# Two attention stages with three-part bfloat16 operands: operands split feature-major and put together per head by DMAs, outputs turned by VectorE, heads written out

**Profiler page.** The page is one execution under the profiler, slowest core; times in us unless marked ns, Lnnn a source line. Parts: engine busy times, 40 slices in busy tenths (PEclk is TensorE's granted clock), DMA queues, the critical chain, the costliest instruction groups (busy, mean ns, idle before and its releaser), DMA issues.

```text
span 2532.1 us, 74597 instructions
## 1 busy us (share of the span) xinstructions
PE 2112.7 (83%) x31244; PEld 1349.4 (53%) x31244; DVE 1609.6 (64%) x2255; ACT 1089.2 (43%) x1967; POOL 36.3 (1%) x20
## 2 busy tenths in 40 slices
PE   2189888889867999799999976898898898896496
PEld 1056666666544666555444453555555555553396
DVE  5977667667655555422214377787687687684797
ACT  2336555556551222211100031576576676676142
POOL 0000000000000000000220000000000000000000
PEclk8589999999987999899999996899999999998698
DMA  2000000000010111200000001000000000000000
GB/s 113 0 2 4 3 3 3 3 3 3 3 65 2 64 52 65 75 0 0 0 1 0 1 1 42 2 3 3 3 3 3 3 3 3 3 3 2 1 0 34
DMA packets 6544, 36.67 MB, mean 14 GB/s; under 512 B 2032, under 2 KB 2544, under 8 KB 5360
## 3 DMA queue, kind: packets, MB, share of 16 engines
q1 hardware_dynamic: 6256, 32.09, 3.5%
HBM read 29.99 MB, written 2.10 MB: 13 GB/s over the span
## 4 chain that ended last, share of the span: by engine, by line
PE 72%; DVE 20%; issue 5%; ACT 2%; DVEq 1%; DMA 0%; ACTq 0%; SPq 0%
PE ps L419 13%; PE ps L441 10%; PE ps L456 10%; DVE mxp L1289 9%; PE ps L569 4%; PE ps L591 4%; PE ps L880 3%; PE ps L624 3%; PE ps L763 2%; PE ps L665 2%; PE ps L700 2%; PE ps L411 2%; PE ps L674 2%; PE ps L407 2%; PE ps L632 2%
## 5 line engine op out<-in xcount | busy, mean ns | idle before, releaser
L971 ACT ACTIVATE arena<-ps 128x512 f32<-128x512 f32 x1472 | 803.4, 569 | 564.5 <-PE ps L441 393.8
L1289 DVE TENSOR_REDUCE mxp<-ps 128x1 f32<-128x1024 f32 (+4 forms) x896 | 823.3, 954 | 84.1 <-PE ps L419 41.0
L441 PE MATMUL ps<-arena 99*32 99x512 bf16 (+3 forms) x5888 | 627.9, 375 | 49.7 <-issue 39.1
L456 PE MATMUL ps<-arena 128*32 128x128 f32 x11008 | 618.2, 277 | 8.9 <-issue 8.7
L419 PE MATMUL ps<-arena 97*32 97x512 bf16 (+4 forms) x6656 | 486.8, 352 | 75.4 <-DVE mxp L1289 63.7
L456 PEld LDWEIGHTS ps<-arena 128*32 128x32 f32 x11008 | 330.7, 110 | 158.3 <-issue 18.2
L419 PEld LDWEIGHTS ps<-arena 97*32 97x32 bf16 x6656 | 161.1, 97 | 230.2 <-DVE mxp L1289 154.1
L441 PEld LDWEIGHTS ps<-arena 99*32 99x32 bf16 x5888 | 193.0, 96 | 109.6 <-issue 49.2
L1284 DVE COPY arena<-ps 99x1024 bf16<-99x1024 bf16 x64 | 41.0, 641 | 149.6 <-PE ps L407 149.6
L407 PE MATMUL ps<-identb,arena 128*99 128x128 bf16 x464 | 59.1, 279 | 87.8 <-DVE t L1274 66.4
L407 PEld LDWEIGHTS ps<-identb,arena 128*99 (+1 forms) x464 | 47.1, 157 | 110.1 <-DVE t L1274 66.7
(11 more groups left out here) (231 smaller groups left out, 2276.6 us busy)
## 6 DMA issues: line engine op xcount, KB each, us to landing
arena<-in_mask SPq DMA_DIRECT2D x16, 800.5 KB, 4.3
arena<-in_w_lin SPq DMA_DIRECT2D x1, 4096.0 KB, 12.5
arena<-in_w_ff SPq DMA_DIRECT2D x1, 2304.0 KB, 8.8
X<-in_x SPq DMA_DIRECT2D x1, 2048.0 KB, 8.4
out_x<-X SPq DMA_DIRECT2D x1, 2048.0 KB, 6.3
ctxT<-in_ctxT SPq DMA_DIRECT2D x1, 1664.0 KB, 8.7
wx<-in_wx SPq DMA_DIRECT2D x2, 768.0 KB, 10.1
ctxT<-in_w SPq DMA_DIRECT2D x1, 1024.0 KB, 5.1
```

What stands on the lines that cost most here:

```text
L441: last = pe.matmul(o[G * g:G * g + G, lo:QC], B["KT"][b][0:KROWS, P * j + G * g:P * j + G * g + G], B["QT"][b][0:KROWS, c * QC + lo:c * QC ...
L456: last = pe.matmul(o[32 * g:32 * g + 32, 0:P], B["V"][b][:, j, :], B["Pr"][u % 4][:, P * g:P * g + P], start=j == 0, stop=j == A["last"][4 ...
L971: act.activation(B["Pr"][u % 4][:, lo:QC], SU[u % 2][:, lo:QC], ACT.Exp).then_inc(pr, 1)
L1289: last = dve.tensor_reduce(mxp[:, t, a0 // 1024:a0 // 1024 + 1], o[:, 0:w], AX.X, ALU.max)
```

**Starting point.**

| what | before |
|---|---|
| median of 3 runs | 2532.64 us (2530.61 to 2535.12) |
| the profiled execution: its time, its span | 2533.92 us, 2532.1 us |
| mean granted TensorE clock | 0.915 of full speed |
| TensorE busy | 2112.7 us (83%) |
| VectorE busy | 1609.6 us (64%) |
| ScalarE busy | 1089.2 us (43%) |
| chain that ended last, by engine | PE 72%, DVE 20%, issue 5%, ACT 2% |

**Task.**

```python
# L0_attn, after q and k were normalised, rotated and scaled: causal, 2048 keys, 4 key heads
scores = jnp.einsum('bhqd,bhkd->bhqk', q, k) * scale
scores = jnp.where(causal, scores, jnp.finfo(scores.dtype).min)
attn = jax.nn.softmax(scores, axis=-1)
y = jnp.einsum('bhqk,bhkd->bhqd', attn, v)
...
# L1_xattn: 1601 keys, 16 key heads
q = _split_heads(hidden_states @ q_w.T + q_b)
k = _split_heads(context @ k_w.T + k_b)
v = _split_heads(context @ v_w.T + v_b)
scores = jnp.einsum('bhqd,bhkd->bhqk', q, k) / jnp.sqrt(jnp.float32(HD))
scores = jnp.where(mask, -jnp.inf, scores)
probs = jax.nn.softmax(scores, axis=-1)
ctx = jnp.einsum('bhqk,bhkd->bhqd', probs, v)
```

**Patch.** The plan keeps only the maxima as woven work, spread over all units but the last ten. Q and K of all heads are split once: in the causal attention token-major and then transposed for all heads together, in the other straight from feature-major projections. Per head, the SyncE queue issues six DMAs for the queries and six for the keys, 16 rows each, from SBUF to SBUF, into one of three buffer pairs, and four small DMAs that bring the maxima, turned by a VectorE block transpose, into their rows. Its order is: the maxima of head h; then a wait for the last scores of head h; then the twelve operand DMAs of head h+3; then the maxima of head h+1. The product with V accumulates a whole head in one bank, which VectorE turns by a block transpose. The heads are no longer a loop. Constant rows are filled by GpSimd.

```diff
-KPITCH = 100
+NB = 3
...
+    hi_u = n_units - 10
+    share = np.cumsum([0] + [QC - lo + 64 for _, _, lo in units[:hi_u]])
     cost = np.cumsum([0] + [w + 64 for _, _, w in maxima])
...
+    for m in range(n_max):
+        after[int(np.searchsorted(share, cost[m] * share[-1] / cost[-1], side="right")) - 1].append(m)
...
+            def load_queries(A, h):
+                done = A["ld_op"][h % NB]
+                for n, (row, times) in enumerate(((0, 3), (48, 2), (80, 1))):
+                    src = FQ[n][DH * (h % 8):DH * (h % 8) + DH, h // 8, :]
+                    for i in range(times):
+                        sp_.dma_start(QT[h % NB][row + DH * i:row + DH * i + DH, :], src).then_inc(done, 16)
+            def load_keys(A, h, parts, width):
+                for i, n in enumerate((0, 1, 2, 0, 1, 0)):
+                    sp_.dma_start(KT[h % NB][DH * i:DH * i + DH, 0:width], parts[n]).then_inc(A["ld_op"][h % NB], 16)
+            def load_maxima(A, h):
+                sp_.wait_ge(A["nm"], h + 1)
+                q = QT[h % NB][96:97, :]
+                for b in range(4):
+                    x = nmt[32 * b:32 * b + 32, :]
+                    y = bass.AP(tensor=q.tensor, offset=q.offset + pitch + 32 * b, ap=[[pitch, 2], [128, 16], [1, 32]])
+                    sp_.dma_start(y, x).then_inc(A["ld_nm"][h % NB], 16)
+            def operands(A, keys_of):
+                for h in range(NB):
+                    load_queries(A, h)
+                    keys_of(h)
+                for h in range(H):
+                    load_maxima(A, h)
+                    if h + NB < H:
+                        sp_.wait_ge(A["st"], (h + 1) * A["n_units"])
+                        load_queries(A, h + NB)
+                        keys_of(h + NB)
+            def keys0(h):
+                g = DH * (h // 4)
+                load_keys(S0, h, (fk_hm[g:g + DH, :], fk_hm[64 + g:64 + g + DH, :], fk_l[g:g + DH, :]), S)
+            def keys1(h):
+                g = DH * (h % 8)
+                load_keys(S1, h, [FK[n][g:g + DH, h // 8, :] for n in range(3)], CP)
+            sp_.wait_ge(s["pads"], 13)
+            RA.all_emptied(sp_, "qk0")
+            operands(S0, keys0)
...
-                    if m < 2:
-                        for j in range(8 * m, min(8 * m + 8, A["tiles"])):
-                            last = pe.transpose(o16[0:KROWS, P * (j % 8):P * (j % 8) + P],
-                                                B["k"][:, j, kv_of(h), 0:KROWS], identb[:, :])
-                    elif m < 4:
-                        for j in range(8):
-                            last = pe.transpose(o16[0:SPL, P * j:P * j + P], B["q"][:, 8 * (m - 2) + j, h, :],
-                                                identb[:, :])
...
-                    else:
-                        for j in range(8):
-                            last = pe.transpose(o16[SPL:P, P * j:P * j + P], B["aug"][:, 8 * (m - NP + 2) + j, :],
...
+                def maxima(m, h):
+                    if m == 0:
+                        pe.wait_ge(A["ld_op"][h % NB], 16 * 12 * (h // NB + 1))
+                    n = M * h + m
+                    o = RW.to_fill(pe, ring_d, n)
...
+                    if u == 0:
+                        pe.wait_ge(A["ld_nm"][h % NB], 16 * 4 * (h // NB + 1))
+                    if h * U + u >= 2:
+                        pe.wait_ge(A["pr"], h * U + u + 1)
...
-                        last = pe.matmul(o[32 * g:32 * g + 32, 0:P], B["V"][b][:, j, :],
-                                         B["Pr"][u % 4][:, P * g:P * g + P], start=j == 0,
-                                         stop=j == A["last"][4 * c + g])
-                    if u == U - 1 or A["units"][u + 1][0] != c:
+                    o = RA.banks[h % 2] if u else RA.to_fill(pe, ring_o, h)
+                    pe.wait_ge(A["pr"], h * U + u + 3)
+                    b0 = lo // P
+                    for g in range(4):
+                        last = pe.matmul(o[G * g:G * g + G, P * c + G * b0:P * c + P], V[h % 2][:, j, :],
+                                         Pr[u % 4].rearrange("p (b g i) -> p b g i", b=4, g=4)[:, b0:4, g, :],
+                                         start=j == 0, stop=u == U - 1 or A["units"][u + 1][0] != c)
+                    if u == U - 1:
                         last.then_inc(RA.full, 1)
-                def outputs(h, half, n, slot):
-                    RA.emptied(pe, ring_o, NC * h + 2 * half + 1)
-                    o = RW.to_fill(pe, ring_d, n, slot)
-                    for j in range(2):
-                        last = pe.transpose(o[:, P * j:P * j + P], B["O"][:, P * (2 * half + j):P * (2 * half + j) + P],
-                                            identf[:, :])
-                    last.then_inc(RW.full, 1)
...
+                for m in range(M):
+                    maxima(m, 0)
+                scores(0, 0)
+                for h in range(H):
                     for u in range(U):
                         if u < U - 1:
-                            scores(h, b, u + 1)
-                        elif not final:
-                            RW.emptied(pe, ring_d, n0 + k - 1)
-                            scores(h + 1, 1 - b, 0)
...
+                            scores(h, u + 1)
+                        elif h < H - 1:
+                            scores(h + 1, 0)
+                        if h < H - 1:
+                            for m in A["after"][u]:
+                                maxima(m, h + 1)
                         if u:
-                            values(h, b, u - 1)
-                        elif not (isinstance(h, int) and h == 0):
-                            values(h - 1, 1 - b, U - 1)
-                for m in range(NP):
-                    prep(m, 0, 0, m, m % 2)
-                RW.emptied(pe, ring_d, NP - 1)
-                scores(0, 0, 0)
-                head(0, 0, NP, 0)
...
+                            values(h, u - 1)
+                        elif h:
+                            values(h - 1, U - 1)
+                values(H - 1, U - 1)
...
+            def operand_transposes(n, src):
+                o = RA.to_fill(pe, "qk0", n).bitcast(BF16)
+                for q, x in enumerate(src):
+                    last = pe.transpose(o[0:x.shape[1], P * q:P * q + P], x, identb[:, :])
+                last.then_inc(RA.full, 1)
+            pe.wait_ge(s["low_done"], 1)
+            for g in range(2):
+                operand_transposes(g, [ks_hm[:, 8 * g + t, :, :].rearrange("p n d -> p (n d)") for t in range(8)])
+            for g in range(2):
+                operand_transposes(2 + g, [ks_l[:, 8 * g + t, :] for t in range(8)])
+            for g in range(4):
+                pe.wait_ge(s["low_done"], g + 2)
+                for n in range(3):
+                    operand_transposes(4 + 3 * g + n, [qs[g % 2][n][:, t, P * k:P * k + P]
+                                                       for k in range(KD) for t in range(4)])
+            pe.wait_ge(s["pads"], 13)
+            RA.all_emptied(pe, "qk0")
+            attention(S0, "attn0", "o0")
...
-                    o = RA.to_empty(act, ring_o, NC * h + c, c % 2)
-                    act.activation(B["O"][:, P * c:P * c + P], o[:, 0:P], ACT.Copy).then_inc(RA.free, 1)
...
-                    if m < 2:
-                        w = P * (min(8 * m + 8, A["tiles"]) - 8 * m)
-                        last = dve.tensor_copy(B["KT"][b][0:KROWS, 1024 * m:1024 * m + w], o16[0:KROWS, 0:w])
-                    elif m < 4:
-                        last = dve.tensor_copy(B["QT"][b][0:SPL, 1024 * (m - 2):1024 * (m - 1)], o16[0:SPL, 0:1024])
...
+                        ch.link(dve.tensor_copy(nmh[:, 0:T], nm[:, :]))
+                        ch.link(tt(nmh[:, T:2 * T], nm[:, :], nmh[:, 0:T], ALU.subtract))
+                        dve.transpose(nmt, nmh).then_inc(A["nm"], 1)
+                def outputs(h):
+                    o = RA.to_empty(dve, ring_o, h)
+                    ch.wait()
+                    dve.transpose(Ot, o).then_inc(RA.free, 1)
+                    RA.emptied(dve, ring_o, h)
+                    o = Ot.rearrange("p (n d) -> p n d", d=32)
+                    ch.link(dve.reciprocal(recip, o[:, :, DH]))
+                    ch.mark(tt(Y[:, :, h * DH:h * DH + DH], o[:, :, 0:DH],
+                               recip.unsqueeze(2).broadcast_to([P, T, DH]), ALU.mult))
+                for m in range(M):
...
+                        if u == 4 and h:
+                            outputs(h - 1)
+                outputs(H - 1)
+                ch.wait()
...
+            def rest_block(n):
+                dst, o, x, w = block_of(n)
+                b = RD.to_empty(dve, "q1" if n >= 8 else "k1", n % 8)
+                dve.wait_ge(s["cast_h"], 5 + n + 1)
+                if n >= 2:
+                    dve.wait_ge(s["low_done"], 5 + n - 1)
+                bias = (0 if n >= 8 else 2) + o
```

(280 more changed lines are left out.)

311 lines of the change are left out of this document (85 added, 226 removed).

**Estimate beforehand.** VectorE's maxima were taken to bind most of a second-attention head. From 2533 us, heads save 170, the earlier start 40, and stops at head changes add 286: 2609 us; 2605 us was predicted, range 2500 to 2680 us.

**Outcome.** The kernel now needs 3.4% more time.

The changed kernel takes 2617.4 us (median of four runs, 2616.7 to 2625.3) against 2533.6 us before: a ratio of 1.0339, 95% interval 1.0317 to 1.0362. The profiled execution has a span of 2614.8 us at a mean granted clock of 0.877.

The account below looks back on a forecast made before the run.

Parts of the forecast that it names:

- the new stop: At 26 head changes, all engines wait for 16 DMA issues and landing, then TensorE restarts slower: 11 us each, 286 us.
- the price: At a head change, 16 DMA issues of about 0.5 us take 8 us, and landing about 2 us more.
- the loop: In both attentions, the loop's turn with its refilling goes, estimated at 2 us a head.
- transposes and output work: Per head, 45 to 48 operand and maximum transposes go, about 5 us, and four output transposes, about 1 us.
- VectorE binds most of a head of the second attention: In a second-attention head, 32 maxima of 987 ns on VectorE take 31.6 us.
- ten last units: At the end of a second-attention head, ten units at ScalarE's 0.6 us, within a head of 40 us.
- The 2.3 us of output work on VectorE: In a second-attention head, about 2.3 us of VectorE output work comes on top of 31.6 us of maxima.
- the starts of the attentions: The second attention starts earlier, about 40 us less, as its VectorE stacks shrink to 16 short blocks.
- The way to the other side: DMA issues of 16 SBUF rows at half price: 6 to 7 us a head change, about 2493 us; faster 0.2.

**Why the forecast of slower held, and which terms were off.**

The main cause of the measured outcome is the order of DMAs on the SyncE queue. The four DMAs that carry the next head's maxima, for which the very next scores wait, are issued after the twelve operand DMAs of a head three later, and those wait for the last scores of the current head. With only this order turned, the changed kernel took 2295.6 us, against 2617.4 us with it and 2533.6 us for the kernel before.

The whole account, in three steps: the kernel before 2531.0 us on the chip of the experiments; with its heads written out 2409.9 us (-121); with all of the change, but the maxima first on the queue, 2295.6 us (-114); with the order of the change 2617.4 us (+322).

- **Right: the new stop sits on the path at 26 head changes, 13 in each attention.** The prediction priced it at 16 issues of 0.5 us, 2 us of landing and 1 us of slower restart, 11 us each and 286 us in all. Measured were 12.4 us each and 322 us. The term was mis-sized by the issue: the DMAs of 16 rows from SBUF to SBUF followed each other on the queue every 0.62 us (0.59 us each and a gap), while the rows that were used, two loads of constants at the kernel's start, took 0.47 and 0.49 us, and their gap was left out. In the stop whose rows were read, the last of the sixteen was issued 9.6 us after the first and landed 1.7 us later, 11.3 us in all. That leaves about 1 us of the 12.4 us for the slower restart, as forecast. It is in the trace: the granted clock went from 1.00 to 0.50 in the stop and was 0.55 in the 4 us after it, and TensorE was busy throughout those 4 us.
- **Right in kind: the price goes by the number of DMAs.** The prediction priced the stop by issues and not by bytes. With a quarter of the columns per DMA, six issues still took 3.7 us and the kernel 2623.3 us, against 2617.4 us. With six operand DMAs a head in place of twelve it took 2523.0 us.
- **Mis-sized: the loop.** The prediction took the turn of the loop at 2 us a head, 64 us in all, and took two single intervals, 35.3 and 43.7 us, for the length of a head. They were short ones: every second head of the kernel before took about 41.7 us in the first attention and 51 us in the second, as the loop turned in it. Writing the heads out was worth 121 us by itself. One interval more of each attention in the same trace would have shown it. At the turn TensorE stops twice, for 2.9 and 2.1 us on the chain of the turn that was read, and in all 24 stops of the twelve turns it resumes 1.2 to 1.7 us after a 16 KB packet of the instruction queue has landed; with the heads written out there are no such stops. The Trainium skill, in "Runtime: NRT & Kernel Launch", section "Instruction fetch mechanics", says that prefetch is sequential and that a taken branch to code outside the window on hand stalls until the target is fetched. The trace agrees in kind, by the packets before each restart; it does not name the engine that a packet is for.
- **Mis-sized: transposes and output work.** The prediction took about 6 us a head for the transposes that go, and had a head without the new stop at 28 us in the first attention and 40 us in the second. Measured were 29.8 and 38.8 us. Against the unrolled kernel before, at 33.6 and 42.4 us, the rest of the change saves 3.7 us a head in both. Between the same two kernels, the stretch before a head's first maximum became 4.3 us shorter, and the stretch of the maxima 0.5 us longer. That VectorE binds most of a head of the second attention was right: with the maxima first on the queue, their stretch took 32.7 us, of which the reductions are 31.6 us, and what follows took 6.0 us, the six that the prediction had for its ten last units. The 2.3 us of output work on VectorE added at most 1.1 us.
- **Wrong: the starts of the attentions.** The prediction counted on about 40 us from an earlier start of the second attention. It started 13 us earlier: from the last layer norm's first statistics on the chain to the first maxima went 82.8 us before and 70.1 us after. In place of the stack copies on VectorE, TensorE's projections now set the pace there (the chain holds 14.5 us of the query projection's matmuls in one piece), with three engines handing each block on, and the first head's operands come by twelve DMAs. The first attention even starts 10 us later, which the prediction did not have: on the chain, GpSimd fills the constant rows (four fills of 1.8 us, one after the other), and the first twelve DMAs follow, 9 us to the landing of the last.
- **Why the total came out near the forecast:** 2605 us was forecast. Everything but the stop was forecast to save 210 us and saves 235 us; the stop was forecast at 286 us and costs 322 us. Two terms were low by 25 and 36 us with opposite signs. The 25 us hide a larger pair: the loop was forecast at 64 us and gave 121 us, and all the rest at 146 us and gave 114 us. That the total came within 12 us is in part luck; that the stop outweighs the savings is not.

The way to the other side that the prediction named, issues of short SBUF rows at half the price, did not occur: an issue took 0.59 us, more than the 0.47 to 0.49 us of the loads it was compared with.

**What to carry to other kernels.**

On an in-order DMA queue, what the compute engines wait for next has to be issued before bulk prefetch that waits for a later event; count the issues ahead of it, at the issue time in the trace, and not the bytes. The Trainium skill, in "DMA: Bandwidth & Descriptors", section "Issuing engines are not separate DMA queues", calls the time to initiate a DMA usually small beside the DMA itself. For one DMA the trace agrees only roughly: an issue took 0.62 us with its gap, a quarter of the 2.4 us from an operand DMA's issue to its landing. Twelve in a row made 7.5 us in which nothing computed. When a kernel has a hardware loop, measure several successive turns before taking one interval for its period, since a stop at the turn can hide in every second one.

**What the runs showed of the hardware.**

- Issues on the SyncE queue, with the gap between them, took 0.62 us each whether a DMA moved 64 KB or 16 KB, and 0.66 us for the maxima's DMAs of 2 KB. At the kernel's start, most loads of constants took 0.39 to 0.59 us, and two of the first sixteen took 0.96 and 1.53 us.
- About 11 us of issues a head, and the transfers, beside a running head slowed it by nothing that can be seen: in the second attention, heads with it took 38.8 us with the maxima first on the queue, and the one without it, near the end of the changed kernel, 38.7 us.
- The turn of a loop with two heads of code stopped TensorE for 5.0 us, in two parts, and each part ended 1.2 to 1.7 us after a 16 KB packet of the instruction queue had landed. In the turn that was read, the granted clock was 0.50 to 0.66 in the 8 us behind the first part; behind a stop of 11 us in the changed kernel it was 0.50 to 0.55.
- VectorE's block transpose of a 128x512 float32 tile from PSUM took 0.71 us, once a head; it stands for four TensorE transposes and four ScalarE copies of the kernel before.
